# Queries and keys laid out in DRAM by quarter batch, in the row order of the attention buffers

**Profiler page.** One profiled execution on the slowest core, in us unless ns is written; L12 is line 12 of the kernel. 1 busy time (PEld: TensorE's weight loads), 2 busy tenths in 40 slices (PEclk: granted clock), 3 DMA queues, 4 the chain that ended last, 5 costly groups with the idle time before them and its releaser, 6 DMA issues. The chain is left out here.

```text
span 2453.8 us, 49389 instructions
## 1 busy us (share of the span) xinstructions
PE 2311.5 (94%) x17708; PEld 1990.0 (81%) x17708; DVE 1140.0 (46%) x2462; ACT 729.6 (30%) x1476; POOL 170.3 (7%) x272
## 2 busy tenths in 40 slices
PE   5999999999999699999957999999999999999997
PEld 4899899899899578888846888888888888888885
DVE  4212112112111343443335566766666666666674
ACT  3111011011011121121122444444444444444442
POOL 0000000000000000000001111011101111111101
PEclk9999999999999889999976999999999999999998
DMA  4222222222222414333245445444444444444441
GB/s 136 87 104 86 77 106 91 77 94 94 85 94 76 139 60 171 123 118 140 100 159 130 133 136 145 142 128 144 134 145 128 145 132 147 127 145 133 145 115 53
DMA packets 196803, 289.93 MB, mean 118 GB/s; under 512 B 32560, under 2 KB 134960, under 8 KB 196720
## 3 DMA queue, kind: packets, MB, share of 16 engines
q1 hardware_dynamic: 192096, 286.39, 37.0%
q10 hardware_dynamic: 4624, 2.40, 0.4%
HBM read 185.92 MB, written 100.66 MB: 117 GB/s over the span
## 5 line engine op out<-in xcount | busy, mean ns | idle before, releaser
L1118 DVE TENSOR_REDUCE at_nmax<-at_pS 128x4 f32<-128x512 f32 x512 | 351.0, 686 | 215.6 <-PE at_pS L824 214.6
L980 ACT ACTIVATE at_probT<-at_pT 128x512 f32<-128x512 f32 x512 | 305.6, 597 | 332.1 <-PE at_pT L848 320.9
L848 PE MATMUL at_pT<-at_qp,at_kbd 100*128 100x128 f32 x2048 | 303.7, 271 | 1.7 <-DMA at_qp<-at_mT_lo 1.5
L848 PEld LDWEIGHTS at_pT<-at_qp,at_kbd 100*128 100x128 f32 x2048 | 277.6, 195 | 3.2 <-DMA at_qp<-at_mT_lo 2.4
L824 PE MATMUL at_pS<-at_kbd,at_qp 96*128 96x256 f32 x1024 | 242.1, 319 | 16.6 <-DMA at_kbd<-k_lo 14.3
L281 ACT ACTIVATE kv_st_hi<-kv_pO,kv_bias_t 128x256 fp32r<-128x256 f32 x128 | 60.9, 476 | 630.4 <-PE kv_pO L445 630.4
L824 PEld LDWEIGHTS at_pS<-at_kbd,at_qp 96*128 96x128 f32 x1024 | 171.5, 199 | 36.8 <-DMA at_kbd<-k_lo 15.4
L355 DVE SCALAR_TENSOR_TENSOR kv_st_lo<-kv_pO,kv_bias_t,kv_st_hi 128x256 fp32r<-128x256 f32 x128 | 62.1, 485 | 297.2 <-ACT kv_st_hi L281 297.2
L373 DVE TENSOR_TENSOR kv_st_n<-kv_pO,kv_bias_n 128x512 f32<-128x512 f32 x64 | 44.3, 692 | 299.5 <-PE kv_pO L455 299.5
L896 PE MATMUL at_pY<-wo_hi,at_att_hi 128*128 128x512 f32 x512 | 148.1, 411 | 5.3 <-DVE at_att_lo L1141 3.5
L445 PE MATMUL kv_pO<-kv_actT_hi,kv_w_hi 128*128 128x256 f32 x1024 | 146.0, 285 | 1.5 <-DVE kv_actT_lo L348 1.5
(11 more groups left out here) (135 smaller groups left out, 3687.5 us busy)
## 6 DMA issues: line engine op xcount, KB each, us to landing
at_qp<-q_hi SPq DMA_DIRECT2D x256, 128.0 KB, 2.8
at_kbd<-k_hi SPq DMA_DIRECT2D x512, 64.0 KB, 2.8
kv_x<-in_ctx_dram SPq DMA_DIRECT2D x32, 512.0 KB, 4.2
k_hi<-kv_st_hi SPq DMA_DIRECT2D x32, 512.0 KB, 2.8
k_lo<-kv_st_lo SPq DMA_DIRECT2D x32, 512.0 KB, 3.7
v_rows<-kv_st_n SPq DMA_DIRECT2D x32, 512.0 KB, 2.7
q_x<-in_x_dram SPq DMA_DIRECT2D x32, 512.0 KB, 8.1
q_hi<-q_st_hi SPq DMA_DIRECT2D x16, 1024.0 KB, 4.3
```

The costliest lines, as they stand in the source:

```text
L848: last = nc.tensor.matmul(pT[u % 2][:, h, :], kbd[n][:, a, q, c, :], qp[n][:, q, c, :], start=True, stop=True)
L980: nc.scalar.activation(probT[u % RING][:, :, :], pT[u % 2][:, :, :], ACT.Exp).then_inc(exped, 1)
L1118: nc.vector.tensor_reduce(by_head[:, half * 2:half * 2 + 2, :, c], pS[u % 2][:, :, :].rearrange("p (j a) k -> p j a k", a=2), AX.X, ALU.ma ...
```

**Starting point.**

| | before |
|---|---|
| time, median of 3 runs | 2456.56 us (2456.21 to 2465.1) |
| profiled execution, its own time | 2455.57 us |
| its span | 2453.8 us |
| TensorE busy | 2311.5 us (94%) |
| VectorE busy | 1140.0 us (46%) |
| ScalarE busy | 729.6 us (30%) |
| DMA | 289.93 MB in 196803 packets, mean 118 GB/s |
| keys and values, 60 to 860 us | TensorE busy 775.82 of 800.00 us, DMA share 0.26, 94 GB/s |
| queries, 930 to 1170 us | TensorE busy 240.00 of 240.00 us, DMA share 0.38, 139 GB/s |
| attention, 1300 to 2400 us | TensorE busy 1067.72 of 1100.00 us, DMA share 0.48, 136 GB/s |

**Reference program.**

```python
def interfere(x):
    return x + 0.1 * amp[0] * jnp.einsum('bhsdi,hij->bhsdj', x, interference)

def attention(q, k, v):                      # q is _layernorm(x), k and v are the context
    qh, kh, vh = (interfere(proj(q, Wq, bq)), interfere(proj(k, Wk, bk)), interfere(proj(v, Wv, bv)))
    scores = jnp.einsum('bhqdm,bhkdm->bhqkm', qh, kh) / math.sqrt(dk)
    weights = jax.nn.softmax(scores, axis=3)
    out = jnp.einsum('bhqkm,bhkdm->bhqdm', weights, vh)
    return out.transpose(0, 2, 1, 3, 4).reshape(b, s, dm) @ Wo.T + bo

x = x + jnp.tanh(g_xattn[0]) * attention(...)
x = x + jnp.tanh(g_ffn[0]) * routed_bias(_layernorm(x))     # top 8 of 64 experts
```

**Patch.** The scratch tensors of queries and keys are laid out by quarter batch, in the order of the rows of `qp` and `kbd`, with the part that is used twice (the high part) written twice. A quarter of a batch is then loaded by one DMA of 96 rows for `qp` and two of 48 rows for `kbd`, with 4 KB in a row, in place of three and six with pieces of 1 KB; the rows of `kbd` change their order with those of `qp`. A staging half is stored by 24 DMAs (8 strips of 16 rows, three slots each) with pieces of 1 KB, in place of two with pieces of 2 KB, so 1.5 times the bytes are written.

```diff
--- before.py
+++ after.py
@@ -31,6 +31,9 @@
 EPS = 1e-5
 COUPLING = 0.1
 
+QC = 2
+NQ = KC // QC
+Q_SLOTS, K_SLOTS = (0, 1, 0), (0, 0, 1)
 PASSES = ((0, 0), (0, 1), (1, 0))
 
 
@@ -123,7 +126,7 @@
             dve.wait_ge(gates_ready, 1)
 
 
-def projection_stage(nc, k, tag, src, group, normalise, scale, w_t, b_t, out_hi, out_lo, w_n=None, b_n=None, out_n=None):
+def projection_stage(nc, k, tag, src, group, normalise, scale, w_t, b_t, out_q, slots, w_n=None, b_n=None, out_n=None):
 
 
 
@@ -136,6 +139,7 @@
     CH = BANK // P
     outs = KC + (tiles * halves if natural else 0)
     OB = 4
+    STORES = HE * len(slots)
     XR = tiles
     assert outs % OB == 0 and XR >= 2
 
@@ -218,9 +222,13 @@
                     load(g + 1, False)
                 for h in range(halves):
                     sp.wait_ge(res_out, g * outs + CH * (h + 1))
-                    for st, out in ((st_hi[h], out_hi), (st_lo[h], out_lo)):
-                        sp.dma_start(out[bass.ds(g * tiles, tiles), :, h * BANK:(h + 1) * BANK].rearrange("b p n -> p b n"),
-                                     st[:, :, :, :].rearrange("p b c t -> p b (c t)")).then_inc(stored[h], 16)
+                    for e in range(HE):
+                        rows = slice(e * DK, (e + 1) * DK)
+                        for j, part in enumerate(slots):
+                            st = (st_hi, st_lo)[part][h]
+                            sp.dma_start(out_q[h, bass.ds(g * tiles, tiles), :, e % 2, j, :,
+                                               (e // 2) * QC * P:(e // 2 + 1) * QC * P].rearrange("b n d x -> d (b n) x"),
+                                         st[rows, :, :, :].rearrange("d b (n c) t -> d (b n) (c t)", c=QC)).then_inc(stored[h], 16)
                 if natural:
                     for t in range(tiles):
                         sp.wait_ge(res_out, g * outs + KC + halves * (t + 1))
@@ -235,7 +243,7 @@
             step(groups - 2, False)
             step(groups - 1, True)
             for h in range(halves):
-                sp.wait_ge(stored[h], 32 * groups)
+                sp.wait_ge(stored[h], 16 * STORES * groups)
             if natural:
                 for t in range(tiles):
                     sp.wait_ge(stored_n[t], 16 * groups)
@@ -276,7 +284,7 @@
 
                 h = c // CH
                 if c % CH == 0:
-                    wait(act, stored[h], g * 32)
+                    wait(act, stored[h], g * 16 * STORES)
                 act.wait_ge(result, g * outs + c + 1)
                 nc.scalar.activation(st_hi[h][:, :, c % CH, :].bitcast(F32R),
                                      pO[c % OB][:, 0:group].rearrange("p (b t) -> p b t", t=P),
@@ -584,7 +592,7 @@
             last.then_inc(r_turned, 1)
 
 
-def attention_output_stage(nc, k, q_hi, q_lo, k_hi, k_lo, v, x, out):
+def attention_output_stage(nc, k, q3, k3, v, x, out):
 
 
 
@@ -596,8 +604,6 @@
 
     UB = 2 * KC
     UH = HE // 2
-    QC = 2
-    NQ = KC // QC
     UQ = UB // NQ
     SR = 3 * PR
     QR = SR + 4
@@ -605,7 +611,7 @@
     VC = DK + 1
     HALF = PAIRS * QC
     MOVES = 4
-    LOADS = 9
+    LOADS = 3
     RING = 8
     T_LAG, PV_LAG = 8, 9
     halves = D // BANK
@@ -759,15 +765,12 @@
                 if isinstance(b, int) and b == 0:
                     sp.wait_ge(zeroed, n + 1)
                 wait(sp, shifted, (b - 1) * UB + (n + 1) * UQ)
-                cols = slice(n * QC * P, (n + 1) * QC * P)
-                for j, q in enumerate((q_hi, q_lo, q_hi)):
-                    sp.dma_start(qp[n][j * PR:(j + 1) * PR, :, :, :].bitcast(F32).rearrange("r q c t -> r q (c t)"),
-                                 q[b].rearrange("(q r) n -> r q n", r=PR)[:, :, cols]).then_inc(qk_in[n], 16)
-                for j, kk in enumerate((k_hi, k_hi, k_lo)):
-                    for a in range(2):
-                        r = j * PR + a * DK
-                        sp.dma_start(kbd[n][r:r + DK, a, :, :, :].bitcast(F32).rearrange("r q c t -> r q (c t)"),
-                                     kk[b].rearrange("(q r) n -> r q n", r=PR)[a * DK:(a + 1) * DK, :, cols]).then_inc(qk_in[n], 16)
+                sp.dma_start(qp[n][0:SR, :, :, :].bitcast(F32).rearrange("r q c t -> r (q c t)"),
+                             q3[n // 2, b, n % 2].rearrange("a j d x -> (a j d) x")).then_inc(qk_in[n], 16)
+                for a in range(2):
+                    r = a * SR // 2
+                    sp.dma_start(kbd[n][r:r + SR // 2, a, :, :, :].bitcast(F32).rearrange("r q c t -> r (q c t)"),
+                                 k3[n // 2, b, n % 2, a].rearrange("j d x -> (j d) x")).then_inc(qk_in[n], 16)
 
             def place_maxima(b, n):
 
@@ -1265,7 +1268,7 @@
         return nc.dram_tensor(name, shape, F32).ap()
 
 
-    q_hi, q_lo, k_hi, k_lo = (scratch(n, [B, P, KC * S]) for n in ("q_hi", "q_lo", "k_hi", "k_lo"))
+    q3, k3 = (scratch(n, [NQ // 2, B, 2, 2, len(Q_SLOTS), DK, PAIRS * QC * S]) for n in ("q3", "k3"))
     v = scratch("v_rows", [B * S, D])
     with ExitStack() as ctx:
         def sb(name, shape, dt=F32):
@@ -1279,8 +1282,8 @@
         with ExitStack() as mixing:
             k.C = mixing.enter_context(nc.sbuf_tensor("C", [P, KC, P], F32))
             constants_stage(nc, k, interference, amp, g_xattn, g_ffn)
-            projection_stage(nc, k, "kv", rows_c, 2 * P, False, 1.0, wk, bk, k_hi, k_lo, wv, bv, v)
-            projection_stage(nc, k, "q", rows_x, 4 * P, True, DK ** -0.5, wq, bq, q_hi, q_lo)
+            projection_stage(nc, k, "kv", rows_c, 2 * P, False, 1.0, wk, bk, k3, K_SLOTS, wv, bv, v)
+            projection_stage(nc, k, "q", rows_x, 4 * P, True, DK ** -0.5, wq, bq, q3, Q_SLOTS)
         k.wo_parts = [sb(f"wo_{part}", [P, KC, D], F32R) for part in ("hi", "lo")]
         k.e_parts = [sb(f"e_{part}", [2 * E, D], F32R) for part in ("hi", "lo")]
         k.routerT = sb("routerT", [P, KC, E])
@@ -1288,7 +1291,7 @@
         k.bo_gated = sb("bo_gated", [P, D])
         k.minus_gate = sb("minus_gate", [P, 1])
         output_weights_stage(nc, k, wo, bo, router_weight, router_bias, expert_bias)
-        attention_output_stage(nc, k, q_hi, q_lo, k_hi, k_lo, v, x, out)
+        attention_output_stage(nc, k, q3, k3, v, x, out)
 
 
 # ---- launch: one core; inputs and outputs as the reference has them ----
```

**Forecast.** TensorE was taken to set attention's pace, with merged loads hidden, and to be never idle in the query projection, where the price lies. 33 + 7 - 4 = 36 us more gave 2492 us, between 2466 and 2522.

**Outcome.** New time over old: 1.063, so slower.

| | before | after |
|---|---|---|
| time, median | 2456.39 us (4 runs) | 2613.17 us (2609.98 to 2616.63, 4 runs) |
| ratio, 95% interval | | 1.063 [1.0602, 1.0657] |
| span of the profiled execution | 2453.8 us | 2611.0 us |
| TensorE, busy and mean granted clock | 2311.5 us, 0.972 | 2348.4 us, 0.942 |
| DMA | 289.93 MB in 196803 packets | 323.79 MB in 193255 packets |

A forecast was written before the change was run, and what follows sets the result against it.

The forecast's parts named there:

- where the loss would arise, and how it reaches TensorE: Query projection: x comes 6 us later behind 24 stores; TensorE stops some 5.5 us in each of six groups, 33 us.
- The estimate of 5 us from issue to x: Query projection: x arrives 5 us after its load is issued, against 9.0 us before, so x comes 6 us later.
- the price of a store, 0.46 us: Query projection: SyncE issues each of 24 stores in 0.46 us, 11 us in all, so x loads go out 10 us later.
- drained while being issued: Query projection: most stores will have drained by the time the x loads are issued, hence 5 us from issue to x.
- The stated alternative: Query projection: thin 16-row stores drain slower than issued, x comes 10 us later, about 2520 us; no separate chance given.
- The sum: Whole kernel: 33 us of TensorE stops plus 7 us at the stage end minus 4 us in attention, 36 us.
- the end of the stage: End of query projection: 11 us of issuing and about 3 us of landing replace some 7 us, 7 us more.
- Attention: Attention: merged loads are hidden; three loads save about 2.7 us of the first key wait, at most 2 later, say 4.
- Keys: Stage with keys and values: key stores have 20 us until the next use and cost nothing.

**Why the prediction was wrong.**

The forecast was 2492 us, and the changed kernel took 2613.17 us. The main cause of the slowdown: each of the new stores of queries reads 16 adjacent rows of the staging buffer and moves its 128 KB in about 1.0 us, 131 GB/s on average. The 24 stores of a half so hold SyncE for 23.4 us, and the x loads behind them in its order come late. With all 128 rows in each store, and the same number of stores, bytes and pieces of 1 KB, a store takes 0.51 us and the kernel 2513.8 us instead of 2613.17 us. With 16 rows that lie 8 apart, sent to the same places in DRAM, it takes 0.66 us and the kernel 2554.45 us.

**Right: where the loss would arise, and how it reaches TensorE.** The forecast said that x would come late behind the stores, that VectorE's normalisations would then hold the transpose bank, and that TensorE would stop in the six groups whose x follows stores. After the change TensorE waits 11.75 us for the normalised tile and 3.93 us for the bank in one group (its x loads issued at 1013.38 us), and 99.2 us in the six groups (twelve waits of 2.89 to 15.56 us); before it did not wait there. One thing differs: the forecast had TensorE stop at the second transpose, for the bank, but 76.7 of the 99.2 us are waits at the first, for the normalised tile itself, as x came later than forecast. With the x loads issued ahead of the second half's stores, and the stores left slow, the time falls from 2613.17 to 2519.37 us. The estimate of 5 us from issue to x held as well: issued at 1013.38, used at 1018.44.

**Wrong: the price of a store, 0.46 us.** This is the step that failed. The 0.46 us was the time from one issue to the next of attention's key loads, of 64 KB each into 16 rows, and was carried over to stores of 128 KB as if an issue had a fixed price. That row shows how fast SyncE handed out a few loads, not how fast they moved. Those loads were also no stand-in for the stores: each fills other 16 rows than the one before it, and while they and the query loads ahead of them were in flight, the DMA rate was mostly 170 to 290 GB/s (40 equal parts of 1501 to 1505 us of the kernel before):

```profile
GB/s 236 205 287 215 184 215 184 184 256 246 184 205 205 174 266 287 236 185 195 307 174 92 266 82 164 205 246 195 174 72 72 174 185 225 41 10 41 16 15 10
```

No row of the kernel before has stores from 16 rows, so their price was a guess. The forecast then had the stores "drained while being issued"; in fact SyncE could issue no faster than they drained: of a half's stores the second took 0.43 us to issue, and from then on they went out every 1.00 us. So x went out 23.4 us after the half was ready, not 11. The stated alternative, thin stores that drain slower than they are issued, was the true case, but its price was put at 2520 us: x 10 us late. It was 18 us late in that group: from the first store of the half to the first use of x 28.5 us (989.97 to 1018.44), where it had been 10.2 us (1016.49 to 1026.66).

**Missing: the clock.** The granted clock was 1.00 from 880 to 1240 us before. After, in the same group, it is at 0.50 for a few us behind each of the two stops, and eight matmuls take up to 3.76 instead of 1.98 us. TensorE's busy time from the first x load to the last result rose by 28.0 us (385.65 to 413.64) with the same 1807 matmuls. That and the 99.2 us of waits at the transposes make up the 127.3 us by which this stretch grew. The sum had only the waits. The price went by the number of stops and not by their length: 12 stops of 99.2 us in all added 28.0 us, 12 of 55.8 us in all added 26.4 us (rows 8 apart), and nine of 35.3 us in all added 17.5 us (all 128 rows), about 2 us a stop.

**Undersized: the end of the stage.** 7 us more were forecast. The stage's last result is followed by 31.6 us instead of 8.2 us, 23.4 us more, again by the pace of the stores. With 128 rows in each store it is 14.5 us, 6.4 us more.

The kernel with 128 rows in each store is the check of the rest of the sum, since its stores do go out every 0.51 us: TensorE waits 35.3 us (33 forecast) and the end takes 6.4 us more (7 forecast). It still took 2513.8 us, not 2492 us: TensorE's busy time in the stretch is 17.5 us above that of before (403.18 against 385.65 us), which is the clock again, and nothing came back in attention. These parts are from its profiled execution, which took 2524.26 us, the longest of four.

**Attention: small as forecast, and not to be seen in the time.** Waits of TensorE for keys fell from 14.3 to 11.3 us, 3.0 us of the 4 forecast; the first of them fell by 1.0 us, where 2.7 were forecast. But from the first load of the output weights to the end the profiled executions took 1198.1 us before, 1202.3 us after, and 1194.9 to 1204.5 us in the four runs that changed only how queries are stored or when x is loaded. No gain can be read from that spread. The loads had been hidden, as the profile before said, and a hidden cost that shrinks returns nothing.

**Keys: right that they cost nothing.** The 24 key stores of a half, 64 KB each, also from 16 adjacent rows, take 12 us (506.70 to 518.6 in one group), at 132 GB/s (512 to 518 us), the rate of the query stores. TensorE's busy time there is unchanged, 776.78 against 775.82 of 800 us. The x loads there stand behind the value stores, which come later in the group: its last key store goes out at 531.45 us and its x loads at 545.54 us. That this is the reason is read from the order alone.

What stays open: the change that takes away the duplicated part alone (fewer bytes, as thin as these) was not tried, nor were stores in an order in which neighbours take different strips of rows. With pieces of 2 KB from 16 adjacent rows the kernel took 2592.8 us, 20 us less than with pieces of 1 KB, and a store 0.97 us. One run does not tell these 20 us from scatter entirely: 7.4 us of them lie behind the query projection.

**What to carry to other kernels.**

Before many thin DMAs replace a few wide ones, work out their rate and not only their issue: look for a transfer in the trace with the same number and position of rows, many of them one behind the other, and read its rate from the DMA view; the time of a few issues does not show it. Where there is none, the price is open, and the range has to say so. Then see what stands behind them on the same issuing engine, since a load that waits in that order can stop an engine that the stores themselves never touch. And price a new stop of TensorE at more than its length: here the lower clock behind it cost about 2 us a stop.

**What the runs showed of the hardware that was not expected.**

- 128 KB in pieces of 1 KB took 1.00 us from 16 adjacent rows, 0.66 us from 16 rows that lie 8 apart, to the same places in DRAM, and 0.51 us from all 128 rows, to other places. The rates were near 100 with short peaks, 186 to 224, and mostly 200 to 340 GB/s.
- While the stores of 16 adjacent rows ran alone (997 to 1007 us), their packets took 84% of the 16 DMA engines' time at 135 GB/s; with stores of all 128 rows (979 to 989 us) it was 81% at 267 GB/s. A high DMA share did not mean much data.
- Stores with rows 8 apart took about 0.6 us each to issue from the first one on, those of all 128 rows 0.33 to 0.47 us.
